# Attention on eight cores: where a head's row-sum split and the next head's Q bound and selection stand in the order of steps

## The chip, the cores and the metric

The program runs on the 8 cores of one Trainium2 chip, with no traffic between the cores. Each core has a matrix engine (PE), a vector engine (DVE), an activation engine (ACT), GpSimd (POOL) and a sync engine (SP); POOL and SP only issue DMAs here. Each engine works through its own list of instructions in order, and an instruction may wait for a semaphore that another engine raises. The metric is the device time of the slowest core in microseconds (us); lower is better.

## The reference, cut to what matters

One transformer layer on `x` of shape (2, 4096, 2048): a layer norm, causal attention with 16 query heads and 4 key/value heads of width 128, then a second layer norm and a gated feed-forward part with low-rank experts. The change touches the attention alone:

```python
scores = jnp.einsum('bqhgd,bkhd->bhgqk', q, k) * scale
scores = jnp.where(causal, jnp.float32(-1000000000.0), scores)
weights = jax.nn.softmax(scores, axis=-1)
out = jnp.einsum('bhgqk,bkhd->bqhgd', weights, v)
```

## The kernel before

A core owns 1024 query rows of one batch (two blocks of 512, A and B) and computes the keys and values of that batch itself. The program has four stages: keys and values; attention; output projection with the second norm; feed-forward. By the trace, attention lies between about 355 and 891 us of the span.

**A head is 18 steps.** The loop at L1079 runs over 16 heads `h` and steps `j` = 0 to 17. A step handles one pair of key tiles. `scores(h, j)` (L654) puts two score matmuls (L670) into one of two PSUM slots of a ring, `pq0` and `pq1`, then one exponential on ACT (L683) with a per-head bias `nb`; pairs 0 to 5 also get a causal mask on DVE (L694). `outputs(h, j - 3)` (L699), three steps later, multiplies by V (L718), and after every second pair `row_sums` (L731) adds the weights up with four narrow matmuls (L736) into one PSUM bank `b_l`. So the last three pairs of a head are finished in steps 0 to 2 of the next one, and the first row sums of the next head come in step 4.

**End of a head.** The first row sums of a head overwrite `b_l`, so they wait until `l_split` (L771) of the head before has copied it: DVE writes the sums rounded to bf16 into `lhi` (L772) and the remainder into `llo` (L776). `combine` (L779, step 4) takes a ring slot, spreads the sums over the partitions with four matmuls (L782), and ACT takes logarithm (L789) and exponential (L793) to get the reciprocal. `normalise` (L796, step 6) multiplies on DVE (L798). `o_evac` (L744) moves finished output sums out of PSUM on DVE at five pairs of a head (L751, L755, L761, L762, L765); its last part follows pair 17.

**The Q of later heads.** While head `h` runs, Q of head `h + 2` is projected: `q_mm` (L563, matmuls L575) in steps 3 to 7 for the first half and 12 to 16 for the second. Both halves use one PSUM bank. `q_evac` (L582, step 7) takes the first half out (L588) and squares it (L597), `q_norm` (L600, step 10) sums the squares with a matmul (L603) and DVE reduces them to a maximum (L607). The first `q_mm` of step 12 waits for that L607, because it writes the same bank. Heads 14 and 15 have no `q_mm`.

**Bound and selection** are for head `h + 1`. `q_bound` (L610) computes the bias `nb` from the largest norms: two one-column operations on DVE (L614, L617), a logarithm and an exponential on ACT (L620, L623), and one more on DVE (L629). `q_select` (L632) writes three mixtures of the two query blocks, `qv`, with six DVE operations (L638 and L643, three each).

The order is written out by hand; the semaphores follow it. The piece that decides it, in step 2 of a head, is

```python
if h + 1 < NH and j == 2:
    q_bound(h + 1)
    q_select(h + 1)
if h >= 1:
    if j == 2:
        l_split(h - 1)
    if j == 4:
        combine(h - 1)
```

and the wait of the first row sums of a head (in `row_sums`) is

```python
wts = [('ve', l_free['v'])] if rnd == 0 else []
```

where `l_free['v']` is set by `l_split` to the end of the `llo` operation.

Of the kernel before, what the change touches and what calls it, by code (L numbers as in the profile page):

```python
# [20 lines left out]
NH = 16  # L21
# [81 lines left out]
def build_program():  # L103
# [61 lines left out]
    with es:  # L165
# [376 lines left out]
        NPR = len(pairs)  # L542
# [16 lines left out]
        def load_wq(g):  # L559
            P.wait('gpsimd', 'pe', q_pe[(g - 2, 1)])  # L560
            q_dma[g] = P.dma('gpsimd', wq_sb[g % 2], wq_h[g], sem=f'dQ{g % 2}')
# [48 lines left out]
        def q_bound(g):  # L610
            kv = g // 4
            qm = qmx[g % 2]
            v = P.g('vector', [
                lambda e: e.tensor_max(qm[:, 2:3], qm[:, 0:1], qm[:, 1:2]),  # L614
            ], waits=[('ve', qn_ve[(g, 1)])], inc='ve')
            v = P.g('vector', [
                lambda e: e.tensor_mul(qm[:, 2:3], qm[:, 2:3], kmax[:, kv:kv + 1]),  # L617
            ], waits=[('ve', v)], inc='ve')
            s = P.g('scalar', [
                lambda e: e.activation(out=qm[:, 3:4], in_=qm[:, 2:3], func=AF.Ln),  # L620
            ], waits=[('ve', v)], inc='sc')
            s = P.g('scalar', [
                lambda e: e.activation(out=qm[:, 3:4], in_=qm[:, 3:4], func=AF.Exp, scale=0.5),  # L623
            ], waits=[('sc', s)], inc='sc')
            wts = [('sc', s)]
            if g >= 2:
                wts.append(('sc', exp_sc[(g - 2, NPR - 1)]))
            nb_ve[g] = P.g('vector', [
                lambda e: e.tensor_scalar_mul(nb[g % 2], qm[:, 3:4], -1.0),  # L629
            ], waits=wts, inc='ve')  # L630

        def q_select(g):  # L632
            wts = [('ve', q_ev[(g, 1)]), ('dCon', d_consts)]
            if g >= 2:
                wts.append(('pe', s_pe[(g - 2, NPR - 1)]))
            qa, qb = q_sb[g % 3][:, 0:512], q_sb[g % 3][:, 512:1024]
            v1 = P.g('vector', [
                (lambda v=v: (lambda e: e.tensor_scalar_mul(  # L638
                    qv_sb[g % 2][:, v * 512:(v + 1) * 512], qa, vsel_sb[:, v:v + 1])))()
                for v in range(3)  # L640
            ], waits=wts, inc='ve')
            qv_ve[g] = P.g('vector', [
                (lambda v=v: (lambda e: e.scalar_tensor_tensor(  # L643
                    qv_sb[g % 2][:, v * 512:(v + 1) * 512], qb, vsel_sb[:, 3 + v:4 + v],
                    qv_sb[g % 2][:, v * 512:(v + 1) * 512], op0=ALU.mult, op1=ALU.add)))()
                for v in range(3)
            ], waits=[('ve', v1)], inc='ve')
# [51 lines left out]
        def outputs(h, j):  # L699
            kv = h // 4  # L700
            pr = pairs[j]
            n = h * NPR + j
            ps = p_sb[n % NPB]
            wts = [('ve', msk_ve[(h, j)]) if pr['mask'] is not None else ('sc', exp_sc[(h, j)])]
            if j == 0:
                wts.append(('ve', o_free['B']))
            if j in v_begin:
                wts.append(('ve', o_free['V']))

            def mk(tile, u):  # L710
                kt, src, off, cols, q0, acc, _ = tile
                if acc == 'B':
                    bank, first, end = b_ob, j == 0 and u == 0, j == 15 and u == 1
                elif acc == 'A':
                    bank, first, end = b_oa, j == 2, j == 5
                else:
                    bank, first, end = b_oa, j % 4 == 0 and u == 0, j % 4 == 1 and u == 1
                return lambda e: e.matmul(bank[:, q0:q0 + cols],  # L718
                                          V_sb[:, kt * 512 + kv * 128: kt * 512 + (kv + 1) * 128],
                                          ps[:, off:off + cols],  # L720
                                          start=first, stop=end, skip_group_check=True)
            av_pe[(h, j)] = P.g('tensor', [mk(t, u) for u, t in enumerate(pr['tiles'])],
                                waits=wts, inc='pe')
            if j % 2 == 1:
                row_sums(h, j // 2)
            if (h, j) == (NH - 1, NPR - 1):
                l_split(h)
            if j in o_ends:
                o_evac(h, o_ends[j], av_pe[(h, j)])

        def row_sums(h, rnd):  # L731
            def mk(jj, u):
                kt, src, off, cols, q0, _, sel = pairs[jj]['tiles'][u]
                g = 2 * (jj % 2) + u
                ps = p_sb[(h * NPR + jj) % NPB]
                return lambda e: e.matmul(b_l[32 * g:32 * g + 32, q0:q0 + cols],  # L736
                                          lsel_sb[:, 32 * sel:32 * sel + 32], ps[:, off:off + cols],
                                          start=(rnd == 0), stop=(rnd == NPR // 2 - 1),
                                          skip_group_check=True)
            wts = [('ve', l_free['v'])] if rnd == 0 else []  # L740
            l_pe[h * (NPR // 2) + rnd] = P.g('tensor', [mk(2 * rnd + jj, u) for jj in range(2) for u in range(2)],
                                             waits=wts, inc='pe')
# [28 lines left out]
        def l_split(h):  # L771
            v = P.g('vector', [lambda e: e.tensor_copy(lhi, b_l[:, 0:512])],  # L772
                    waits=[('pe', l_pe[(h + 1) * (NPR // 2) - 1])] + ([('pe', comb_rr[(h - 1, 'pe')])] if h else []),
                    inc='ve')
            l_free['v'] = P.g('vector', [
                lambda e: e.tensor_tensor(llo, b_l[:, 0:512], lhi, op=ALU.subtract),  # L776
            ], waits=[('ve', v)], inc='ve')
# [34 lines left out]
        def xo_load(m):  # L812
            if m >= NI:
                return
            if m >= NEV:
                P.wait('sync', f'oR{m % NEV}', xr_tok[m - NEV])
                P.wait('sync', 'pe', lg_pe[(m - NEV) // 4])
            half, oc = m // NCH, m % NCH
            xo_tok[m] = (f'dR{m % NEV}', P.dma('sync', ev[m % NEV], xo_oc[oc, :, half * TD:(half + 1) * TD],
                                               sem=f'dR{m % NEV}'))  # L820
# [232 lines left out]
        def load_wo(lo, hi, sem, v):  # L1053
            P.wait('gpsimd', sem, v)
            for oc in range(lo, hi):
                wo_tok[oc] = (f'dO{oc}', P.dma('gpsimd', wo_t[oc], wo_h[oc], sem=f'dO{oc}'))
# [22 lines left out]
        for h in range(NH):  # L1079
            for j in range(NPR):  # L1080
                if h == 12 and j == 1:
                    load_wo(0, 6, 'pe', s_pe[(11, NPR - 1)])
                    P.wait('sync', 'sc', exp_sc[(11, 0)])
                    for m in range(NEV // 2):
                        xo_load(m)
                if h == 14 and j == 1:
                    load_wo(8, NCH, 'pe', q_pe[(NH - 1, 1)])
                scores(h, j)
                g = h + 2
                if g < NH:  # L1090
                    if j in QA:
                        q_mm(g, 0, *QA[j])
                    if j in QB:
                        q_mm(g, 1, *QB[j])
                    if j == 10:
                        q_norm(g, 0)
                    if j == 7:
                        q_evac(g, 0)
                    if j == 16:
                        q_evac(g, 1)  # L1100
                if g + 1 < NH and j == 17:
                    load_wq(g + 1)
                if h + 1 < NH and j == 1:
                    q_norm(h + 1, 1)
                if j >= LAG:
                    outputs(h, j - LAG)
                elif h >= 1:
                    outputs(h - 1, NPR - LAG + j)
                if h + 1 < NH and j == 2:
                    q_bound(h + 1)  # L1110
                    q_select(h + 1)
                if h >= 1:
                    if j == 2:
                        l_split(h - 1)
                    if j == 4:
                        combine(h - 1)
                    if j == 6:
                        normalise(h - 1)
        load_wo(6, 8, 'pe', s_pe[(NH - 1, NPR - 1)])
        for j in range(NPR - LAG, NPR):  # L1120
            outputs(NH - 1, j)
# [457 lines left out]
```

How the kernel before makes its waits and increments, by code:

```python
        def run(e, dst=dst, src=src, s=s):  # L75
            e.dma_start(out=dst, in_=src, allow_slow_non_contiguous=slow).then_inc(s, 16)
# [3 lines left out]
    def wait(self, eng, sem, v):  # L80
        if not v:
            return
        s = self.sems[sem]
        self.streams[eng].append(lambda e, s=s, v=v: e.wait_ge(s, v))
# [6 lines left out]
        def run(e, builders=tuple(builders), ws=ws, inc=inc, incn=incn):  # L91
            for sname, v in ws:
                e.wait_ge(sems[sname], v)
            last = None
            for f in builders:
                last = f(e)
            if inc is not None:
                last.then_inc(sems[inc], incn)
# [1352 lines left out]
        @blk.sync  # L1451
        def _(e):
            for f in P.streams['sync']:
                f(e)
            for i in range(NSTG):
                e.wait_ge(sems[f'oS{i}'], n_out[i])
```

## Time and profile before

| | us |
|---|---|
| median of 3 runs | 2818.56 |
| lowest and highest of them | 2546.22, 2992.38 |
| the profiled execution, device time | 2545.65 |
| its span (first to last instruction, slowest core) | 2544.1 |
| PE busy in the span | 2375.6 (93%) |
| DVE busy | 825.6 (32%) |
| ACT busy | 621.8 (24%) |

All eight cores have spans between 2537.1 and 2544.1 us. Busy time is a sum over four stages that differ; a matmul counts as busy until its modelled end, so PE at 93% isn't PE at its peak. All times of the trace are from the start of the span of core 7.

### The profile page before, as it was taken

To read this page: it belongs to the slowest core of one execution; us is meant where nothing else is said; L and a number is where in the kernel's file an instruction comes from. 1 tells how busy PE (TensorE), PEld (TensorE's weight loads), DVE (VectorE), ACT (ScalarE), POOL (GpSimd) and SP (SyncE) were. 2 spreads that over 40 slices of the span, in tenths; PEclk is the share of its full clock that TensorE was granted. 3 is DMA by queue.
4 is the path that set the end of the run, shared out by engine and by line. 5 is a ranking of instruction groups with operands and counts; after the bars stand their busy time and mean duration, and the time that the engine had idled before them with its cause. 6 is when DMAs were issued, how large, how long until landed. Compare 5 with 4: busy or idle time off the path is not lost.

```text
span 2544.1 us, 32192 instructions; the slowest of 8 cores (2537.1 to 2544.1 us)
## 1 busy us (share of the span) xinstructions
PE 2375.6 (93%) x11348; PEld 1027.8 (40%) x11348; DVE 825.6 (32%) x1503; ACT 621.8 (24%) x788; POOL 78.3 (3%) x148
## 2 busy tenths in 40 slices
PE   5599998888888879999999999999999999999999
PEld 2244443333333334444444444444444444444444
DVE  3142234445444414433333333211233333333111
ACT  3144435555665623211111111000011111110000
POOL 1000000000000000000000000000000000000000
PEclk9799998889988989999999999999999999999999
DMA  9513110110113575023444222767443233433773
GB/s 156 92 25 65 29 17 17 17 18 17 18 30 58 83 178 158 21 52 60 79 79 76 49 54 54 151 162 174 95 79 69 51 58 60 79 75 63 171 158 94
DMA packets 58345, 193.46 MB, mean 76 GB/s; under 512 B 11304, under 2 KB 15912, under 8 KB 50000
## 3 DMA queue, kind: packets, MB, share of 16 engines
q0 software_dynamic: 23808, 139.99, 31.6%
q1 hardware_dynamic: 34384, 51.41, 6.5%
q8 instruction: 99, 1.62, 0.3%
q14 instruction: 54, 0.44, 0.1%
HBM read 306.18 MB, written 25.18 MB: 130 GB/s over the span
## 4 chain that ended last, share of the span: by engine, by line
PE 88%; DMA 4%; DVE 4%; issue 2%; ACT 1%; DVEq 0%; POOL 0%; SPq 0%; ACTq 0%; POOLq 0%
PE pq L1208 30%; PE pq L1370 15%; PE pq L670 5%; PE pq L395 4%; PE pq L718 4%; PE pq L432 4%; PE pq L575 4%; PE pq L836 4%; PE pq L1235 4%; PE pq L1220 4%; PE pq L1286 4%; DMA gl_rtok<-rst_d 2%; PE pq L736 2%; DMA dw_ev<-xo_oc 1%; PE pq L1023 1%
## 5 line engine op out<-in xcount | busy, mean ns | idle before, releaser
L1208 PE MATMUL pq<-dv_xln,dw_wsl 128*128 128x512 bf16 x3584 | 810.1, 379 | 0.1
L1208 PEld LDWEIGHTS pq<-dv_xln,dw_wsl 128*128 128x128 bf16 x3584 | 350.1, 98 | 424.4 <-issue 3.5
L1370 PE MATMUL pq<-dx_x2s,dw_wsl 128*128 128x512 bf16 x1792 | 390.4, 379 | 2.6 <-DVE ds_x L1270 1.4
L683 ACT ACTIVATE wc_p<-pq,gl_nb 128x1024 bf16<-128x1024 f32 (+4 forms) x288 | 290.5, 1041 | 86.5 <-PE pq L670 79.4
L1253 ACT ACTIVATE ds_s<-pq 128x512 bf16<-128x512 f32 x112 | 66.9, 597 | 938.8 <-PE pq L1235 920.5
L1270 DVE TENSOR_TENSOR ds_x<-ds_s,pq 128x512 bf16<-128x512 bf16 x108 | 74.3, 688 | 650.4 <-PE pq L1235 639.1
L1370 PEld LDWEIGHTS pq<-dx_x2s,dw_wsl 128*128 128x128 bf16 x1792 | 174.8, 98 | 215.5 <-issue 5.7
L718 PE MATMUL pq<-wc_p,pp_V 128*128 128x512 bf16 (+3 forms) x576 | 165.7, 371 | 0.1
L1388 DVE TENSOR_TENSOR dx_stg<-pq,dx_stg 128x512 f32<-128x512 f32 x64 | 41.7, 687 | 332.3 <-PE pq L1370 164.7
L575 PE MATMUL pq<-pp_xlnown,wc_wq 128*128 128x512 bf16 x512 | 143.5, 400 | 0.1
L1220 PE MATMUL pq<-dp_c,dw_wsl 128*128 128x512 bf16 x448 | 133.2, 379 | 1.7 <-DVE dp_d L1033 1.7
L736 PE MATMUL pq<-wc_p,gl_lsel 128*32 128x512 bf16 (+3 forms) x576 | 60.1, 385 | 79.5 <-DVE wc_p L694 79.5
L1235 PE MATMUL pq<-dp_d,dw_wsl 128*128 128x512 bf16 x448 | 133.1, 379 | 1.1 <-DVE xg_x L1261 1.0
L1286 PE MATMUL pq<-ds_x,dw_wsl 128*128 128x512 bf16 x432 | 128.5, 379 | 0.0
L836 PE MATMUL pq<-pp_acat,wo_w 128*128 128x512 bf16 x512 | 118.6, 389 | 1.4 <-DVE dw_ev L847 1.4
L1246 ACT ACTIVATE ds_s<-pq 128x512 bf16<-128x512 f32 x112 | 66.3, 592 | 195.0 <-PE pq L1220 194.9
L670 PE MATMUL pq<-wc_q,pp_K 128*128 128x512 bf16 (+3 forms) x384 | 111.5, 376 | 0.5 <-ACT wc_p L683 0.5
L432 PE MATMUL pq<-wkv_wv,wa_xr 128*128 128x512 bf16 x384 | 86.6, 379 | 0.0
L718 PEld LDWEIGHTS pq<-wc_p,pp_V 128*128 128x128 bf16 x576 | 57.8, 101 | 69.9 <-issue 9.8
L395 PE MATMUL pq<-wa_xr,wkv_wk 128*128 128x512 bf16 x384 | 84.9, 379 | 0.0
L575 PEld LDWEIGHTS pq<-pp_xlnown,wc_wq 128*128 128x128 bf16 x512 | 51.6, 103 | 64.3 <-issue 14.2
L836 PEld LDWEIGHTS pq<-pp_acat,wo_w 128*128 128x128 bf16 x512 | 49.6, 100 | 68.5 <-issue 14.8
(173 smaller groups left out, 1720.2 us busy)
## 6 DMA issues: line engine op xcount, KB each, us to landing
dw_wsl<-w_h POOLq DMA_DIRECT2D x56, 1216.0 KB, 9.7
dw_wsl<-w2b_h POOLq DMA_DIRECT2D x16, 960.0 KB, 10.4
dw_wsl<-w2a_h POOLq DMA_DIRECT2D x16, 896.0 KB, 9.9
wa_xr<-x_tiles POOLq DMA_DIRECT2D x6, 2048.0 KB, 41.1
wc_wq<-wq_h POOLq DMA_DIRECT2D x16, 512.0 KB, 5.8
dw_ev<-xo_oc SPq DMA_DIRECT2D x32, 256.0 KB, 4.3
wo_w<-wo_h POOLq DMA_DIRECT2D x16, 512.0 KB, 14.5
xres_d<-dw_ev SPq DMA_DIRECT2D x32, 256.0 KB, 3.3
```

The source lines that it names most:

```text
L395: return P.g('tensor', [(lambda hc: (lambda e: e.matmul(c_k[kv][:, 0:CK], wk_sb[:, hc * 512 + kv * 128: hc * 512 + (kv + 1) * 128], x_view ...
L432: v_pe[j] = P.g('tensor', [(lambda hc: (lambda e: e.matmul(c_v[sub % 2][:, 0:512], x_view(j)[:, hc, sub * 128:(sub + 1) * 128], wv_sb[:, h ...
L575: (lambda hc=hc: (lambda e: e.matmul(bank[:, 0:512], wq_sb[g % 2][:, hc * 128:(hc + 1) * 128], xlnown[:, hc * TOWN + half * 512: hc * TOWN ...
L670: return lambda e: e.matmul(b_s[r][:, off:off + n], K_sb[:, kv * S + kt * 128: kv * S + (kt + 1) * 128], mov, start=True, stop=True, skip_ ...
L683: lambda e: e.activation(out=ps[:, lo:hi], in_=b_s[r][:, lo:hi], func=AF.Exp, bias=nb[h % 2]),
L718: return lambda e: e.matmul(bank[:, q0:q0 + cols], V_sb[:, kt * 512 + kv * 128: kt * 512 + (kv + 1) * 128], ps[:, off:off + cols], start=f ...
L836: (lambda h: (lambda e: e.matmul(o_bank[m][:, 0:TD], wo_t[oc][:, h * 128:(h + 1) * 128], acat[:, half * NH * TD + h * TD: half * NH * TD + ...
L1208: ms = [(lambda hc, bank=bank, wo_=wo_: (lambda e: e.matmul(bank[:, 0:TD], w[:, wo_ + hc * 128: wo_ + (hc + 1) * 128], xln2[tt][:, hc * TD ...
L1220: done[n] = P.g('tensor', [(lambda eh, bank=bank, bo_=bo_, cc=cc: (lambda e: e.matmul(bank[:, 0:TD], w[:, bo_ + eh * 128: bo_ + (eh + 1) * ...
L1235: return [(lambda eh: (lambda e: e.matmul(bank[:, 0:TD], w[:, bo_ + eh * 128: bo_ + (eh + 1) * 128], dd[:, eh * TD:(eh + 1) * TD], start=F ...
L1286: return P.g('tensor', [(lambda eh: (lambda e: e.matmul(pb[4 + 2 * k + eh][:, 0:TD], w[:, OA2 + eh * 128: OA2 + (eh + 1) * 128], x2buf(n, ...
L1370: ms.append((lambda j=j, t=t: (lambda e: e.matmul(banks[t][:, 0:TD], w[:, j * 128:(j + 1) * 128], x2s[:, j * 2 * TD + t * TD: j * 2 * TD + ...
```

## The change

`l_split(h)` is called for every head inside `outputs`, behind the row sums of pair 17 and ahead of the last `o_evac`; before, it was called there for head 15 alone and otherwise at the end of step 2, behind bound and selection. `q_bound` moves from step 2 to step 5, `q_select` from step 2 to step 8. Nothing is added or removed; no DMA and no matmul changes its place in its queue.

```diff
@@ outputs
             if j % 2 == 1:
                 row_sums(h, j // 2)
-            if (h, j) == (NH - 1, NPR - 1):
+            if j == NPR - 1:
                 l_split(h)
             if j in o_ends:
                 o_evac(h, o_ends[j], av_pe[(h, j)])
@@ the loop over heads and steps
-                if h + 1 < NH and j == 2:
+                if h + 1 < NH and j == 5:
                     q_bound(h + 1)
+                if h + 1 < NH and j == 8:
                     q_select(h + 1)
                 if h >= 1:
-                    if j == 2:
-                        l_split(h - 1)
                     if j == 4:
                         combine(h - 1)
```

On DVE, around the change of heads (from the mask of pair 2 in step 2 on; `wc_acc` is the output sum of the head that ends, `wc_p` are weights), before:

```order
L694 TENSOR_TENSOR wc_p_69<-wc_p_69,gl_tri 128x128
L765 SCALAR_TENSOR_TENSOR wc_acc_74<-pq,gl_vsel,wc_acc_74 128x512
L762 SCALAR_TENSOR_TENSOR wc_acc_74<-pq,gl_vsel,wc_acc_74 128x512
L614 TENSOR_TENSOR gl_qmx_170<-gl_qmx_170 128x1
L617 TENSOR_TENSOR gl_qmx_170<-gl_qmx_170,gl_kmax 128x1
L629 TENSOR_SCALAR gl_nb_172<-gl_qmx_170 128x1
L638 TENSOR_SCALAR wc_qv_63<-wc_q_59,gl_vsel 128x512 x3
L643 SCALAR_TENSOR_TENSOR wc_qv_63<-wc_q_59,gl_vsel,wc_qv_63 128x512 x3
L772 CAST wc_lhi<-pq 128x512
L776 TENSOR_TENSOR wc_llo<-pq,wc_lhi 128x512
```

and after:

```order
L694 TENSOR_TENSOR wc_p_69<-wc_p_69,gl_tri 128x128
L772 CAST wc_lhi<-pq 128x512
L776 TENSOR_TENSOR wc_llo<-pq,wc_lhi 128x512
L765 SCALAR_TENSOR_TENSOR wc_acc_74<-pq,gl_vsel,wc_acc_74 128x512
L762 SCALAR_TENSOR_TENSOR wc_acc_74<-pq,gl_vsel,wc_acc_74 128x512
```

The two operations of `l_split` moved ahead of the eleven that stood before them; bound and selection are gone from this place.

On DVE, from the last mask (step 5) to the reduction of the first-half norms (step 10), before:

```order
L694 TENSOR_TENSOR wc_p_72<-wc_p_72,gl_tri 128x128
L798 TENSOR_TENSOR pp_acat<-wc_acc_74,wc_rl 128x512 x2
L588 TENSOR_SCALAR wc_q_60<-pq,gl_bq 128x512
L597 TENSOR_TENSOR wc_csq<-wc_q_60 128x512
L751 COPY wc_acc_73<-pq 128x512
L607 TENSOR_REDUCE gl_qmx_169<-pq 128x1
```

and after:

```order
L694 TENSOR_TENSOR wc_p_72<-wc_p_72,gl_tri 128x128
L614 TENSOR_TENSOR gl_qmx_170<-gl_qmx_170 128x1
L617 TENSOR_TENSOR gl_qmx_170<-gl_qmx_170,gl_kmax 128x1
L629 TENSOR_SCALAR gl_nb_172<-gl_qmx_170 128x1
L798 TENSOR_TENSOR pp_acat<-wc_acc_74,wc_rl 128x512 x2
L588 TENSOR_SCALAR wc_q_60<-pq,gl_bq 128x512
L597 TENSOR_TENSOR wc_csq<-wc_q_60 128x512
L751 COPY wc_acc_73<-pq 128x512
L638 TENSOR_SCALAR wc_qv_63<-wc_q_59,gl_vsel 128x512 x3
L643 SCALAR_TENSOR_TENSOR wc_qv_63<-wc_q_59,gl_vsel,wc_qv_63 128x512 x3
L607 TENSOR_REDUCE gl_qmx_169<-pq 128x1
```

The three small operations of the bound now stand between the last mask and `normalise`, and the six of the selection stand directly ahead of L607.

On ACT, the same stretch of a head (`wc_p` are the weights of pairs 2 to 6, `wc_rl` the reciprocal sums), before:

```order
L683 ACTIVATE wc_p_69<-pq,gl_nb_171 128x1024
L620 ACTIVATE gl_qmx_170<-gl_qmx_170 128x1
L623 ACTIVATE gl_qmx_170<-gl_qmx_170 128x1
L683 ACTIVATE wc_p_70<-pq,gl_nb_171 128x896
L683 ACTIVATE wc_p_71<-pq,gl_nb_171 128x768
L789 ACTIVATE wc_rl<-pq 128x1024
L793 ACTIVATE wc_rl<-wc_rl 128x1024
L683 ACTIVATE wc_p_72<-pq,gl_nb_171 128x640
L683 ACTIVATE wc_p_67<-pq,gl_nb_171 128x1024
```

and after:

```order
L683 ACTIVATE wc_p_69<-pq,gl_nb_171 128x1024
L683 ACTIVATE wc_p_70<-pq,gl_nb_171 128x896
L683 ACTIVATE wc_p_71<-pq,gl_nb_171 128x768
L789 ACTIVATE wc_rl<-pq 128x1024
L793 ACTIVATE wc_rl<-wc_rl 128x1024
L683 ACTIVATE wc_p_72<-pq,gl_nb_171 128x640
L620 ACTIVATE gl_qmx_170<-gl_qmx_170 128x1
L623 ACTIVATE gl_qmx_170<-gl_qmx_170 128x1
L683 ACTIVATE wc_p_67<-pq,gl_nb_171 128x1024
```

The bound's logarithm and exponential moved from between the exponentials of pairs 2 and 3 to between those of pairs 5 and 6.

## Rows read from the trace of the kernel before

**Rows 1.** The page, part 4: chain that ended last, shares of the span by engine.

```profile
PE 88%; DMA 4%; DVE 4%; issue 2%; ACT 1%; DVEq 0%; POOL 0%; SPq 0%; ACTq 0%; POOLq 0%
```

**Rows 2.** Waits of PE: engine line <- releaser: us in total, times, longest us.

```profile
PE pq L736 <- DVE wc_p L694: 79.5, 15, 6.9
```

**Rows 3.** Windows: us, busy us per engine (instructions), PEclk, DMA share, GB/s; about one head.

```profile
421.70:456.10 34.40, 29.00 (x147) 11.34 (x146) 16.02 (x33) 20.54 (x23) 0.53 (x1) 0.90 0.09 16
```

**Rows 4.** Timeline of head 2: start us, us, engine, line, operation [idle before <-releaser].

```profile
422.02 0.23 DVE L694 TENSOR_TENSOR wc_p<-wc_p,gl_tri 128x128 bf16<-128x128 bf16 x1 [0.33 <-ACT wc_p L683]
...
423.52 0.15 DVE L614 TENSOR_TENSOR gl_qmx<-gl_qmx 128x1 f32<-128x1 f32 x1
...
423.83 0.33 PE L718 MATMUL pq<-wc_p,pp_V 128*128 128x256 bf16 x2
424.03 0.20 ACT L620 ACTIVATE gl_qmx<-gl_qmx 128x1 f32<-128x1 f32 x1 [2.18 <-DVE gl_qmx L617]
...
424.47 1.80 ACT L683 ACTIVATE wc_p<-pq,gl_nb 128x896 bf16<-128x896 f32 x2
424.70 0.15 DVE L629 TENSOR_SCALAR gl_nb<-gl_qmx 128x1 f32<-128x1 f32 x1 [0.76 <-ACT gl_qmx L623]
424.94 0.88 DVE L638 TENSOR_SCALAR wc_qv<-wc_q,gl_vsel 128x512 bf16<-128x512 bf16 x3
...
427.92 0.69 DVE L772 CAST wc_lhi<-pq 128x512 bf16<-128x512 f32 x1
...
429.55 0.59 PE L736 MATMUL pq<-wc_p,gl_lsel 128*32 128x512 bf16 x4 [5.39 <-DVE wc_p L694]
```

**Rows 5.** The same timeline, further on, to the second half of Q.

```profile
432.10 1.02 ACT L789 ACTIVATE wc_rl<-pq 128x1024 f32<-128x1024 f32 x1 [5.84 <-PE pq L782]
...
434.18 0.78 ACT L683 ACTIVATE wc_p<-pq,gl_nb 128x640 bf16<-128x640 f32 x1
...
435.30 1.29 DVE L798 TENSOR_TENSOR pp_acat<-wc_acc,wc_rl 128x512 bf16<-128x512 f32 x2
...
438.11 0.75 DVE L588 TENSOR_SCALAR wc_q<-pq,gl_bq 128x512 bf16<-128x512 f32 x1 [1.51 <-PE pq L575]
...
439.37 0.68 DVE L751 COPY wc_acc<-pq 128x512 f32<-128x512 f32 x1
...
440.94 0.69 DVE L607 TENSOR_REDUCE gl_qmx<-pq 128x1 f32<-128x512 f32 x1 [0.88 <-PE pq L603]
...
442.83 0.81 PE L575 MATMUL pq<-pp_xlnown,wc_wq 128*128 128x512 bf16 x3
```

**Rows 6.** Windows of the wait in head 2 and what follows (columns as in rows 3).

```profile
424.00:427.70 3.70, 0.16 (x2) 0.00 (x0) 2.81 (x7) 2.15 (x4) 0.00 (x0) 1.00 0.01 2
427.70:434.60 6.90, 5.05 (x16) 1.89 (x17) 1.86 (x5) 2.40 (x3) 0.00 (x0) 0.51 0.00 0
```

**Rows 7.** Timeline of head 0: value product of pair 1, scores of pairs 5, 8; L575.

```profile
363.46 0.33 PE L718 MATMUL pq<-wc_p,pp_V 128*128 128x256 bf16 x2
...
364.04 0.44 PE L670 MATMUL pq<-wc_q,pp_K 128*128 128x128 bf16 x2
...
368.91 0.59 PE L670 MATMUL pq<-wc_qv,pp_K 128*128 128x512 bf16 x2
...
373.72 0.59 PE L575 MATMUL pq<-pp_xlnown,wc_wq 128*128 128x512 bf16 x2
```

**Rows 8.** Timeline of heads 14 and 15 around their first row sums.

```profile
832.38 0.75 DVE L765 SCALAR_TENSOR_TENSOR wc_acc<-pq,gl_vsel,wc_acc 128x512 f32<-128x512 f32 x1
...
844.36 15.09 ACT L683 ACTIVATE wc_p<-pq,gl_nb 128x640 bf16<-128x640 f32 x15
...
864.20 0.38 PE L736 MATMUL pq<-wc_p,gl_lsel 128*32 128x512 bf16 x4 [2.45 <-DVE wc_p L694]
```

**Rows 9.** Windows around two single waits of PE elsewhere (columns as in rows 3).

```profile
136.00:141.00 5.00, 2.92 (x23) 1.26 (x23) 1.44 (x2) 3.75 (x4) 0.00 (x0) 1.00 0.00 0
1084.80:1087.80 3.00, 1.46 (x5) 0.57 (x5) 1.81 (x4) 1.57 (x3) 0.00 (x0) 0.79 0.00 0
```

## The prediction, as put on record before the result was known

> **What bounds the kernel now.** I read the page first, then the waits of PE, then windows of one head's length, then the timeline of one change of heads.
>
> The chain that ended last runs over PE for 88% of the span, and over DVE for 4%, some 100 us [rows 1]. The waits say where most of those lie: PE stood 15 times, 79.5 us in all, before the row-sum matmuls L736 [rows 2]. That is once for each of the heads 1 to 15. In a window of 34.4 us, about one head, PE is busy for 29.00 us, ACT for 20.54 and DVE for 16.02 [rows 3]: no engine is full, so the order counts and not the amount of work.
>
> The timeline of head 2 shows the order [rows 4]. PE has its second value product at 423.83 and then nothing until 429.55, 5.39 us idle. DVE in that time runs the bound (L614 at 423.52, L629 at 424.70), the selection (L638 at 424.94, six operations until 427.92, that is 2.98) and only then the split (L772 at 427.92). The row sums need the split alone. The releaser is named as mask L694, since the masks of pairs 3 and 4 ended last; by the code the wait is on `llo`.
>
> The wait has a second price. The granted clock is 1.00 up to 427.7 and 0.51 from there to 434.6, which is the 1.2 GHz level, and PE is busy for 5.05 us of that stretch [rows 6]; half of it, 2.5 us, is lost.
>
> Together: from the second value product (423.83) to the first Q matmul of step 12 (442.83) head 2 takes 19.00 us [rows 4, 5]. Head 0 has the same matmuls there at the high clock, but no combine, and takes 363.46 to 373.72, 10.26 us [rows 7]. The four combine matmuls add 4 x 0.22 = 0.86 (three matmuls in 0.81, two in 0.59 [rows 5, 7]). So 11.12 would do, and a head loses 19.00 - 11.12 = 7.88 us, which agrees with 5.39 + 2.5.
>
> **The change, part by part,** on head 2's clock, for heads 1 to 13.
>
> *The split goes forward.* The mask of pair 2 ends at 422.02 + 0.23 = 422.25 [rows 4]. From the start of the split to the start of the row sums before took 429.55 - 427.92 = 1.63 us, with two masks in between. So the row sums may start by 423.9. PE comes to them at about 424.1, after its value product. The wait is zero, with 0.2 us to spare. The last `o_evac` now stands behind the split and ends about 1.5 us later than it did; its bank is next written by the value product of pair 2 in step 5, about 2 us after the row sums, so I cost that at nothing, with the combine as cover.
>
> *The combine* follows at 423.83 + (364.04 - 363.46) = 424.41 [rows 4, 7] and ends at 425.27. ACT starts its logarithm some 0.3 us later (an estimate for the last matmul's end and the hand-over), 425.6. The exponential of pair 5 follows after 434.18 - 432.10 = 2.08 us [rows 5], at 427.68, and ends 0.78 later, at 428.46.
>
> *The bound on ACT.* Its logarithm now stands behind the exponential of pair 5, and it waits for DVE, which waits for that exponential through the mask of pair 5. Behind it on ACT the exponential of pair 6 is queued. The chain: hand-over and mask 0.3 (the mask's length 0.23, its end overlapped), L614 to L620 0.51, L620 to the next exponential 0.44 [rows 4]; 1.26 in all. Pair 6 starts at 429.72 and needs 1.0 to 1.1 (15 exponentials in 15.09 [rows 8]): 430.8. The scores of pair 8 take the same ring slot. At full clock PE would be there at 423.83 + (368.91 - 363.46) + 0.86 = 430.14. New wait: 430.9 - 430.14, about 0.75 us.
>
> *The selection on DVE.* It stands ahead of L607, and the first Q matmul of step 12 waits for L607. L620 at 428.46 + 0.3 + 0.51 = 429.27; L629 0.67 later, the next operation 0.24 after that [rows 4]: `normalise` at 430.18. It takes 1.29; L588 to L751 1.26; L751 0.68; the selection 2.98; L607 0.69 [rows 4, 5]. End: 437.08, so PE goes on at 437.1. At full clock it would be there at 423.83 + 11.12 = 434.95, or 435.7 with the wait at pair 8. New wait: about 1.35 us. From below it is zero, if PE comes later; from above the selection's whole 2.98.
>
> The two new waits end 437.1 - 434.95 = 2.15 us later than a head without waits. A head gains 7.88 - 2.15 = 5.73; 13 heads gain 74.5 us. Steps 12 to 17 lie behind the new wait. Their matmuls are the same, and ACT, with 20.54 us of work [rows 3] in a head that would take 34.4 - 5.7 = 28.7, has caught up by then.
>
> *Head 14* has no Q projection and goes at ACT's pace after its stop: 15 exponentials in one piece from 844.36 [rows 8]. Its split can start with L765's place at 832.38, needs 1.5 to the row sums, then 0.3 and 0.86 to the end of the combine, 0.3 to ACT, 2.08 to pair 5: 837.5. The bound costs 1.26 behind it. Gain 844.36 - 837.5 - 1.26 = 5.6. *Head 15* waits 2.45 [rows 8] behind two evacuations of 0.75 [rows 8] that now come after: gain 1.4. *Head 0* gains nothing at its row sums and has the selection ahead of L607: 439.37 + 0.68 + 2.98 + 0.69 = 443.72 against 442.83 by head 2's spacing [rows 5]; it loses 0.9.
>
> **The sum:** 74.5 + 5.6 + 1.4 - 0.9 = 80.6 us. The profiled execution took 2545.65, which is within 0.1% of the lowest of the runs shown (2546.22) and 9.7% under their median; I forecast an execution like it: 2545.65 - 80.6 = 2465.0.
>
> **What the clock does at the new waits** is the open price. One wait of 2.08 us (136 to 141 us) left the clock at 1.00; one of 1.54 us (1084.8 to 1087.8) was followed by a fall, 0.79 in that window [rows 9]; those of 5.39 fell each time. Mine of 0.75 and 1.35 lie under all of these, so I take no fall. The upper end is a stretch as in rows 6 at each wait, the lower end nothing. The Trainium skill ("TensorE: Matmul & The Clock Gate", section "HAM oscillation — how this bites in real kernels") tells of a kernel that stops before every tile and so starts every tile at the lower clock. No run here shows whether waits as short as these repeat that pattern, and rows 9 point both ways. If the pattern holds here, the result is the second or the third rival below.
>
> **The rivals.**
>
> *No new wait* (DVE and ACT quicker than my chain, or PE slower): 13 x 7.88 + 5.6 + 1.4 = 109.4, so 2436. For it: each new wait is the small end of a long chain of estimates. Against it: the selection's 2.98 is more than the time that L607 had to spare, 442.83 - 440.94 - 0.69 = 1.2 [rows 5].
>
> *The clock falls once a head,* at the wait for L607: 2.5 us lost as in rows 6, 13 x 2.5 = 32.5, so 2497.
>
> *Slower than before: the clock falls at both waits,* each time for a full stretch of 6.9 us with PE busy throughout: 2 x 3.45 x 13 = 89.7 over the forecast, 2555. It decides once PE spends 2 x 80.6 / 13 = 12.4 us of a head at 1.2 GHz. Against it: PE works without a stop for 34.4 - 19.00 = 15.4 us of each head [rows 3 to 5], and the 5.05 us of work in rows 6 brought the clock back.
>
> *The change doesn't remove the wait,* because the row sums really wait for the masks of pairs 3 and 4, as the page's releaser says. These now follow split and evacuation: 422.25 + 1.5 + 1.5 + 0.35 = 425.6, a wait of 1.5 where I have none; 13 x 1.5 = 19.5, so 2485. Against it: the code's wait is on `llo`, and those masks belong to pairs that these row sums don't read.
>
> **How the numbers follow.** The forecast has 0.60 (2448 to 2482: each new wait off by half a microsecond either way in 13 heads is 13 us, both together some 17), no new wait 0.12, one fall a head 0.15, falls at both 0.04, masks 0.05, and 0.04 for what I don't see. Below 2494.7, 2% under the profiled execution and about what a measurement of this kernel can tell from no change, lie the forecast, the first and the last rival and some of the second: 0.82 faster. Within 2% are the rest of the second and most of the third: 0.13. Slower 0.05. The range reaches from the first rival to just over the second: 2434 to 2500.
>
> **What would show it.** In the new trace the row-sum wait on L694 is gone from PE's list in heads 1 to 13; PE waits at L670 for ACT's L683, around 0.75 us a head, and at L575 for DVE's L607, around 1.35; a head takes 28.7 us; attention's clock is near 1.00. In head 14 the row sums still wait about 1 us, since PE has no Q there. I am wrong if a wait at L736 of over 2 us stays in heads 1 to 13, if attention's mean clock stays at 0.9, or if L575 waits over 3 us a head.

## The result, and the profile after

| | before | after |
|---|---|---|
| executions compared, us | 2545.37, 2546.22 | 2468.23, 2468.85 |
| the profiled execution, us | 2545.65 | 2468.23 |
| span of its slowest core, us | 2544.1 | 2466.7 |
| one head, mean over heads 1 to 13 (core 1), us | 34.22 | 28.63 |

The ratio of the executions is 0.9697, with a 95% interval of 0.9655 to 0.9738: 3% faster. The medians of all executions, 2682.39 and 2572.39 (four of each kernel), take in some in which the cores of a die ran at a lower granted clock, so here and in the experiments only the others are compared. The forecast was 2465.0; the profiled execution is 3.2 us over it.

The waits of PE in the changed kernel answer to [rows 2] (engine, line, releaser: us in total, times, longest):

```profile
PE pq L575 <- DVE gl_qmx L607: 15.0, 14, 1.4
...
PE pq L670 <- ACT wc_p L683: 9.5, 16, 1.5
...
PE pq L736 <- DVE wc_llo L776: 2.3, 2, 1.1
```

The 79.5 us before the row sums are down to 2.3, in heads 14 and 15 alone. In their place stand the two waits of the forecast: Q matmuls L575 behind L607, and score matmuls L670 behind ACT's L683 (0.53 us in each of heads 1 to 13; the longest, 1.46, is in head 14).

A window of one head, which answers to [rows 3] and, in its PEclk, to [rows 6] (us, busy us per engine with instructions, PEclk, DMA share, GB/s):

```profile
408.60:437.20 28.60, 26.65 (x146) 10.31 (x145) 15.80 (x33) 20.24 (x22) 0.53 (x1) 1.00 0.11 19
```

DVE and ACT do what they did in a head; the head is shorter by some 5.6 us, and the clock, 0.90 before, is 1.00 throughout.

The timeline of head 2, which answers to [rows 4] and [rows 5] (start us, us, engine, line, operation, idle before):

```profile
415.21 0.23 DVE L694 TENSOR_TENSOR wc_p<-wc_p,gl_tri 128x128 bf16<-128x128 bf16 x1 [0.33 <-ACT wc_p L683]
415.39 0.69 DVE L772 CAST wc_lhi<-pq 128x512 bf16<-128x512 f32 x1
...
416.18 0.69 DVE L776 TENSOR_TENSOR wc_llo<-pq,wc_lhi 128x512 bf16<-128x512 f32 x1
...
417.02 0.33 PE L718 MATMUL pq<-wc_p,pp_V 128*128 128x256 bf16 x2
417.28 0.39 PE L736 MATMUL pq<-wc_p,gl_lsel 128*32 128x512 bf16 x4
...
418.79 1.02 ACT L789 ACTIVATE wc_rl<-pq 128x1024 f32<-128x1024 f32 x1 [1.20 <-PE pq L782]
...
420.87 0.78 ACT L683 ACTIVATE wc_p<-pq,gl_nb 128x640 bf16<-128x640 f32 x1
...
422.47 0.20 ACT L620 ACTIVATE gl_qmx<-gl_qmx 128x1 f32<-128x1 f32 x1 [0.82 <-DVE gl_qmx L617]
...
423.69 1.29 DVE L798 TENSOR_TENSOR pp_acat<-wc_acc,wc_rl 128x512 bf16<-128x512 f32 x2
424.17 0.59 PE L670 MATMUL pq<-wc_qv,pp_K 128*128 128x512 bf16 x2 [0.53 <-ACT wc_p L683]
...
426.76 0.87 DVE L638 TENSOR_SCALAR wc_qv<-wc_q,gl_vsel 128x512 bf16<-128x512 bf16 x3
...
429.73 0.68 DVE L607 TENSOR_REDUCE gl_qmx<-pq 128x1 f32<-128x512 f32 x1
430.56 0.81 PE L575 MATMUL pq<-pp_xlnown,wc_wq 128*128 128x512 bf16 x3 [1.41 <-DVE gl_qmx L607]
```

The row sums follow the value product after 0.26 us; `llo` ended 416.87, so the margin is 0.4. Then comes the first new wait at 424.17: the bound's logarithm stands on ACT behind the exponential of pair 5, which ended at 421.65, and starts at 422.47. The second is at 430.56: the selection runs on DVE from 426.76, and L607, which PE needs, starts only at 429.73.

### The profile page after: what moved, and what is told of

Read it like the earlier page. It is cut to its first block, busy times and chain, and to the rows that moved or that the text cites. A ratio compares the mean times of both kernels' runs of the same rounds, so it can differ in the third digit from the quotient of the medians.

```text
span 2466.7 us, 32192 instructions; the slowest of 8 cores (2458.3 to 2466.7 us)
## 1 busy us (share of the span) xinstructions
PE 2349.3 (95%) x11348; PEld 1017.3 (41%) x11348; DVE 823.0 (33%) x1503; ACT 620.5 (25%) x788; POOL 78.3 (3%) x148
## 4 chain that ended last, share of the span: by engine, by line
PE 87%; DMA 5%; DVE 4%; issue 2%; ACT 2%; DVEq 0%; SPq 0%; POOL 0%; ACTq 0%; POOLq 0%
PE pq L1207 31%; PE pq L1369 15%; PE pq L395 4%; PE pq L432 4%; PE pq L836 4%; PE pq L1234 4%; PE pq L1219 4%; PE pq L1285 4%; PE pq L670 4%; PE pq L575 4%; PE pq L718 4%; DMA gl_rtok<-rst_d 2%; PE pq L736 1%; DMA dw_ev<-xo_oc 1%; PE pq L1023 1%
## 5 line engine op out<-in xcount | busy, mean ns | idle before, releaser
L683 ACT ACTIVATE wc_p<-pq,gl_nb 128x1024 bf16<-128x1024 f32 (+4 forms) x288 | 289.3, 1040 | 95.7 <-PE pq L670 93.0
L1269 DVE TENSOR_TENSOR ds_x<-ds_s,pq 128x512 bf16<-128x512 bf16 x108 | 74.3, 688 | 650.4 <-PE pq L1234 639.0
L575 PE MATMUL pq<-pp_xlnown,wc_wq 128*128 128x512 bf16 x512 | 134.8, 381 | 15.0 <-DVE gl_qmx L607 15.0
L670 PE MATMUL pq<-wc_q,pp_K 128*128 128x512 bf16 (+3 forms) x384 | 105.7, 358 | 2.4 <-ACT wc_rl L789 1.2
L575 PEld LDWEIGHTS pq<-pp_xlnown,wc_wq 128*128 128x128 bf16 x512 | 48.5, 98 | 78.2 <-issue 28.0
L1260 DVE TENSOR_TENSOR ds_x<-ds_s,pq 128x512 bf16<-128x512 bf16 x108 | 73.4, 679 | 4.4 <-PE pq L1219 4.4
```

Source lines behind the costliest of these rows:

```text
L575: (lambda hc=hc: (lambda e: e.matmul(bank[:, 0:512], wq_sb[g % 2][:, hc * 128:(hc + 1) * 128], xlnown[:, hc * TOWN + half * 512: hc * TOWN ...
L670: return lambda e: e.matmul(b_s[r][:, off:off + n], K_sb[:, kv * S + kt * 128: kv * S + (kt + 1) * 128], mov, start=True, stop=True, skip_ ...
L683: lambda e: e.activation(out=ps[:, lo:hi], in_=b_s[r][:, lo:hi], func=AF.Exp, bias=nb[h % 2]),
```

## The experiments

Each ratio is to the kernel before. The length of a head is the median distance between successive L772 on core 1, over heads 1 to 13 (two such rows of the changed kernel are 730.41 and 758.99); it is 34.15 us for the kernel before and 28.57 for the changed one, a little under the means of the table. A timeline is of the slowest core where no core is named.

**The changed kernel again.**

> The changed kernel again, as the measure for the others. Theory: 2468 us, ratio to the kernel before 0.970; L736 without a wait in heads 1 to 13, L670 waiting about 0.5 us a head for ACT, L575 about 1.0 for DVE's L607, attention's clock at 1.00. A rival in which the gain belongs to the one execution profiled first would give another ratio, over 0.98.

Measured: 2470.13 to 2470.99, ratio 0.9696 (0.9674 to 0.9718), with the same waits of PE (9.5 and 14.9 us). The gain repeats.

**The split forward alone.** Edit, on the kernel before:

```diff
-            if (h, j) == (NH - 1, NPR - 1):
+            if j == NPR - 1:
                 l_split(h)
...
                 if h >= 1:
-                    if j == 2:
-                        l_split(h - 1)
```

> The split forward, bound and selection left in step 2. Theory: the bound's logarithm stays ahead of the exponential of pair 3 on ACT and now waits for the split and the last evacuation too (ACT goes on at about 426.2 on head 2's clock before), so PE's wait moves from the row sums to the combine matmuls L782, which need pair 3's ring slot: about 2.6 us a head in place of 5.4. 2476 us if the clock stays, 2508 if it falls each time. Rival one: only the split's place counts, bound and selection cost nothing in step 2: 2440 to 2468, at least as fast as the whole change. Rival two: the row sums wait for the masks, which stay behind the selection: 2545.

Measured: 2497.55 median, ratio 0.9804 (0.9785 to 0.9823), a head 30.85 us. Its waits of PE:

```profile
PE pq L782 <- ACT wc_p L683: 37.3, 14, 2.9
PE pq L736 <- DVE wc_llo L776: 2.3, 2, 1.1
```

And its timeline at the place:

```profile
423.27 0.20 ACT L620 ACTIVATE gl_qmx<-gl_qmx 128x1 f32<-128x1 f32 x1 [3.57 <-DVE gl_qmx L617]
...
423.71 1.80 ACT L683 ACTIVATE wc_p<-pq,gl_nb 128x896 bf16<-128x896 f32 x2
...
424.97 0.38 PE L782 MATMUL pq<-wc_lhi,gl_lab 128*128 128x512 bf16 x1 [2.64 <-ACT wc_p L683]
...
426.19 1.49 PE L575 MATMUL pq<-pp_xlnown,wc_wq 128*128 128x512 bf16 x3
```

The wait at the row sums goes, so they waited for the split and not for the masks, which here still follow the selection. A new one of 2.64 us comes one instruction group later: ACT holds the exponential of pair 3 behind the bound's logarithm, which waits 3.57 us for DVE, and the combine needs that exponential's ring slot. The three Q matmuls at 426.19 take 1.49 us where they take 0.81 in the changed kernel: the clock fell behind this wait too, but for 3.4 us and not for the 6.9 of [rows 6], as the windows show (columns as in [rows 3]):

```profile
426.00:429.40 3.40, 3.40 (x10) 1.22 (x8) 1.75 (x6) 2.76 (x3) 0.00 (x0) 0.50 0.01 2
429.40:456.70 27.30, 24.66 (x137) 9.78 (x136) 14.04 (x28) 17.77 (x19) 0.53 (x1) 1.00 0.12 20
380.00:760.00 380.00, 348.08 (x1808) 137.47 (x1808) 197.10 (x406) 251.81 (x271) 9.53 (x18) 0.95 0.16 29
```

So the time lies between the two that were expected, 2476 and 2508. The split's place alone gives 50 of the 77 us. By the timeline the rest needs the bound out of step 2; no run moved the bound without the selection there.

**Bound and selection moved alone.** Edit, on the kernel before:

```diff
-                if h + 1 < NH and j == 2:
+                if h + 1 < NH and j == 5:
                     q_bound(h + 1)
+                if h + 1 < NH and j == 8:
                     q_select(h + 1)
```

> Bound and selection moved to steps 5 and 8, the split left at the end of step 2 behind the last evacuation. Theory: the row sums wait for the two evacuations of 0.75 us, about 1.1 us a head, all that follows shifts with them, and the clock stays up: 2483 us, 15 over the whole change. Rival: the place of the split against the evacuation is covered: 2468. Second rival: the wait of 1.1 us lets the clock fall: 2515.

Measured: 2486.59 median, ratio 0.9760 (0.9738 to 0.9782), a head 29.61 us. PE's wait at the place and the window 380 to 760 us:

```profile
PE pq L736 <- DVE wc_p L694: 18.2, 15, 2.4
```

```profile
380.00:760.00 380.00, 341.54 (x1831) 134.30 (x1865) 203.87 (x427) 262.46 (x284) 9.52 (x18) 1.00 0.17 29
```

As expected: the two evacuations ahead of the split cost a wait of about 1 us (18.2 in all, of which heads 14 and 15 have 2.4 each) and make the head 29.61 - 28.57 = 1.04 us longer than in the changed kernel, with the clock at 1.00. The two parts of the change aren't additive: alone they give 50 and 61 us, together 77. Either alone ends most of the same wait, and leaves 2.64 us before the combine or about 1 before the row sums.

**The wait filled with matmuls.** Edit, on the kernel before, in `row_sums`:

```diff
             wts = [('ve', l_free['v'])] if rnd == 0 else []
+            if rnd == 0 and 1 <= h < NH - 1:
+                r = ring['n'] % 2
+                P.g('tensor', [lambda e: e.matmul(b_s[r][:, 0:512], K_sb[:, h // 4 * S:h // 4 * S + 128],
+                                                  K_sb[:, h // 4 * S:h // 4 * S + 512],
+                                                  start=True, stop=True, skip_group_check=True)] * 16,
+                    waits=[ring['free'][r]], inc='pe')
```

> The kernel before with 16 idle matmuls put ahead of the first row sums of heads 1 to 14, into the ring slot that the combine takes next; nobody reads them. The wait for the split is as long as before, but PE is busy in most of it. Theory: the wait had a second price, the granted clock, and that goes alone: PEclk 1.00 behind the row sums and 2.5 us a head less, 2511 us. Rival: the slow matmuls behind the wait come from something else than PE's idleness, or the clock falls in what is left idle: 2545.

Measured: 2519.30 median, ratio 0.9888 (0.9868 to 0.9907), a head 32.11 us. Its timeline at the place (L743 are the added matmuls; the rows of L772 are L778 here) and a window behind it:

```profile
419.00 0.33 PE L718 MATMUL pq<-wc_p,pp_V 128*128 128x256 bf16 x2
420.78 3.61 PE L743 MATMUL pq<-pp_K 128*128 128x512 bf16 x16 [1.46 <-ACT wc_p L683]
...
424.71 0.38 PE L736 MATMUL pq<-wc_p,gl_lsel 128*32 128x512 bf16 x4 [0.31 <-DVE wc_p L694]
```

```profile
425.00:432.00 7.00, 7.00 (x40) 2.86 (x38) 2.32 (x5) 5.20 (x6) 0.00 (x0) 1.00 0.00 0
```

DVE is as late as before: from the second value product to the row sums it is 424.71 - 419.00 = 5.71 us, and 429.55 - 423.83 = 5.72 in the kernel before [rows 4]. But PE is idle for only 1.46 + 0.31 us of it, and behind the row sums the clock is 1.00 where it was 0.51 [rows 6]. Work that nobody reads makes the kernel 28 us faster, so the second price of the wait is shown. It was expected at 2.5 us a head and 2511 us in all; heads 1 to 13 are shorter by 2.1 on average, from 2.6 in the first to 1.9.

**The selection in step 11.** Edit, on the changed kernel:

```diff
-                if h + 1 < NH and j == 8:
+                if h + 1 < NH and j == 11:
                     q_select(h + 1)
```

> The changed kernel with the selection in step 11, behind L607, in place of step 8. Theory: the wait of L575 for L607 (15.0 us in the changed kernel) goes whole, as the selection has nothing else behind it that is late: 2453 us. Rival: PE then comes to step 12 earlier and meets ACT, which is late since the bound: 2460 to 2468.

Measured: 2449.99 and 2452.70, ratio 0.9630 (0.9609 to 0.9651), a head 27.37 us. The largest waits of PE in heads 1 to 15:

```profile
PE pq L670 <- ACT wc_p L683: 9.5, 16, 1.5
PE pq L736 <- DVE wc_llo L776: 2.3, 2, 1.1
```

L575 is gone from the list, and nothing took its place: the selection ahead of L607 cost 28.57 - 27.37 = 1.20 us a head.

**The bound in step 13.** Edit, on the changed kernel:

```diff
-                if h + 1 < NH and j == 5:
+                if h + 1 < NH and j == 13:
                     q_bound(h + 1)
```

> The changed kernel with the bound in step 13, the selection left in step 8. Theory: the wait of L670 for ACT (0.5 us a head) goes, and since the normalisation no longer stands behind the bound's round trip through ACT on DVE, L607 comes some 1.5 us earlier and L575's wait shrinks to under half: 2450 us. Rival: the two waits are separate and only the 0.5 us goes, while L575's wait grows by as much, since PE comes earlier: 2466.

Measured: a single execution to compare, 2452.64, so no interval; a head 27.60 us. The wait at L670 is gone from heads 1 to 13, but the other is not halved:

```profile
PE pq L575 <- DVE gl_qmx L607: 11.5, 14, 1.1
PE pq L736 <- DVE wc_llo L776: 2.3, 2, 1.1
```

Its timeline of head 2 on core 1:

```profile
415.90 0.33 PE L718 MATMUL pq<-wc_p,pp_V 128*128 128x256 bf16 x2
...
420.87 1.29 DVE L798 TENSOR_TENSOR pp_acat<-wc_acc,wc_rl 128x512 bf16<-128x512 f32 x2
...
422.79 0.75 DVE L588 TENSOR_SCALAR wc_q<-pq,gl_bq 128x512 bf16<-128x512 f32 x1 [0.62 <-PE pq L718]
...
427.62 0.68 DVE L607 TENSOR_REDUCE gl_qmx<-pq 128x1 f32<-128x512 f32 x1
428.45 0.81 PE L575 MATMUL pq<-pp_xlnown,wc_wq 128*128 128x512 bf16 x3 [1.13 <-DVE gl_qmx L607]
```

The time came out as expected and the reason only in part. The normalisation is earlier, but then L588 has to wait 0.62 us for PE, whose Q matmuls of step 7 it reads. From the second value product (415.90 here) to L607 it is 11.72 us, against 429.73 - 417.02 = 12.71 in the changed kernel: 1.0 earlier, not 1.5. PE is 0.7 earlier itself, so its wait in head 2 only shrinks from 1.41 to 1.13.

**Both late.** The changed kernel with the two edits above together.

> The changed kernel with the bound in step 13 and the selection in step 11. Theory: both new waits go, what stays is the change of heads at full clock: 2468 - 9.5 - 15 = 2443 us. Rival: the waits were cover for each other or for ACT, and PE waits for ACT's exponentials in steps 8 to 11 anyway: 2453 or more.

Measured: 2438.12 and 2442.09, ratio 0.9586 (0.9565 to 0.9606), a head 26.67 us: faster than both kernels, and its interval lies clear of the changed kernel's 0.9674 to 0.9718. The window 380 to 760 us, and PE's wait at the row sums:

```profile
380.00:760.00 380.00, 375.50 (x2065) 148.96 (x2063) 225.57 (x471) 293.94 (x317) 13.80 (x26) 1.00 0.26 41
```

```profile
PE pq L736 <- DVE wc_llo L776: 2.3, 2, 1.1
```

PE is busy for 375.5 of 380 us, and in heads 1 to 13 no wait of over 0.1 us is left: what remains there is PE's own work. The 2.3 us are in heads 14 and 15, which also have waits of 0.26 to 0.62 us behind ACT.

## Where the prediction was right, and the step that failed

**The step that failed** is the base of the sum. The prediction started from the profiled execution, 2545.65, though it notes that this is 9.7% under the median, and forecast "an execution like it". Its range, 2434 to 2500, has no term for an execution unlike it: that distance was put at nothing. The median of the four executions of the changed kernel is 2572.39, 72 us above the range's upper end, while 2468.23 and 2468.85 lie in it. The change didn't bring this distance, as the kernel before has it too (2682.39 against 2545.65); its cause stays open. For an execution like the profiled one the mechanism held, as follows, and the gain was 77.4 us where 80.6 was forecast.

**The wait at the row sums** was for the split, and it goes whole in heads 1 to 13, as forecast; the split alone shows that the masks had no part in it, which ends the fourth rival. In heads 14 and 15 a wait of 1.13 us stays, as forecast.

**The clock's share** was right in kind and 0.4 us a head too large. The forecast took half of PE's 5.05 busy us in one early head as lost, 2.5; the filled wait gives 2.1 on average. Not all of the work took double: the four row sums took 0.59 us at the lower clock [rows 4] and 0.39 in the changed kernel. Before, the early heads took 34.4 us and the later ones 34.1, so head 2 stood for all but was a dear one.

**The bound on ACT** was forecast to cost 0.75 us a head at the scores of pair 8; the wait is 0.53 there, and taking the bound away gives 28.57 - 27.60 = 0.97. The second number is larger for two reasons. The bound also held DVE's normalisation back, so without it the wait at L575 shrinks from 1.04 to 0.77 in most heads. And a stop costs more than the idle time that its row names: one matmul lasts 0.38 us, but in a row they start 0.22 apart (two in 0.59, three in 0.81), an overlap of 0.16 that a stop loses. By this estimate it is 0.53 + 0.16 + 0.27 = 0.96.

**The selection on DVE** was forecast at 1.35 us at the first Q matmul of step 12; the wait is 1.41 in head 2 and 1.04 in most heads, and taking it away gives 1.20, which is 1.04 + 0.16. Together the two were forecast at 2.15 and are 28.57 - 26.67 = 1.90; they overlap by the 0.27. So the first rival, no new wait, didn't come about either; the kernel with both late is what it describes.

**The clock at the new waits** stayed up in heads 1 to 13, so neither the second nor the third rival came about. But "I take no fall" failed in head 14. There PE waits 1.13, 0.62, 0.53 and 1.46 us within 8 us on every core. On five of the eight, core 1 (the slowest) among them, the clock then fell for 3.4 us; on cores 2, 3 and 5 it didn't. Core 1, then core 3, the last of the four waits and a window behind it:

```profile
767.49 0.80 PE L670 MATMUL pq<-wc_qv,pp_K 128*128 128x512 bf16 x2 [1.46 <-ACT wc_p L683]
767.70:771.20 3.50, 3.50 (x13) 1.10 (x12) 2.33 (x6) 2.48 (x3) 0.00 (x0) 0.51 1.03 169
```

```profile
769.36 0.59 PE L670 MATMUL pq<-wc_qv,pp_K 128*128 128x512 bf16 x2 [1.46 <-ACT wc_p L683]
769.50:773.00 3.50, 3.50 (x22) 1.24 (x21) 2.80 (x7) 3.48 (x4) 0.00 (x0) 1.00 1.02 160
```

So the argument that short waits leave the clock up, which rested on the two single waits of [rows 9], was not sound in general, and that it held in heads 1 to 13 was in part luck.

**The sum.** Heads 1 to 13: forecast 74.5, measured 13 x (34.22 - 28.63) = 72.7. Ending the wait gave 34.22 - 26.67 = 7.55 a head (26.67 is a head without waits) where 7.88 was forecast, and the two new waits cost 28.63 - 26.67 = 1.96 where 2.15 was; the errors offset each other in part. Heads 0, 14 and 15: forecast 6.1. On core 1, from the first exponential of one head to that of the next, head 0 lost 1.3 (forecast 0.9) and head 14 gained 3.8 (forecast 5.6; the fall of the clock is 1.6 of the difference, as the head took 25.0 to 25.1 us on the cores with it and 23.5 on those without). Head 15, to its last exponential, gained 2.0 (forecast 1.4). That is 4.5, and with 72.7 nearly all of the 77.4 between the two profiled executions.

## What to carry to other kernels

An in-order engine that serves the matrix engine should run first what the matrix engine waits for next, and work needed a head later should stand behind the last operation of this kind. When such work is moved, look at the place where it arrives as you looked at the place that it left: here step 8 was directly ahead of the next operation that PE waits for and step 5 put a round trip between ACT and DVE in a stretch where ACT had no time to spare, and both were worth moving again. A recurring idle of the matrix engine costs more than its length if the clock falls in it, so price the slow work behind it as well.

## What the runs showed of the hardware

Idle matmuls whose result nobody reads kept the granted clock at 1.00 through a wait of about 5.4 us, and that alone was worth 28 us of 2547. Waits of 0.5 and 1.0 to 1.4 us in each of heads 1 to 13 left the clock at 1.00; with waits of 2.6 us in every head (the split alone) it fell in each, for 3.4 us, to a mean of 0.95 over 380 to 760 us. The length of the waits doesn't decide it alone: behind the same four waits of head 14 it fell on five cores and stayed up on three. What decides it there was not tried.
